# Attention with split-precision values: the value bias moved behind the softmax mean, and the value split done straight from the PSUM bank

## The chip, the cores and the metric

One core of one Trainium2 chip. The metric is the device time of one execution in microseconds, lower is better. Engines: PE (matrix product), DVE (vector), ACT (scalar functions), POOL (GpSimd), SP (issues DMAs).

## The reference

Layer normalisation, causal attention with 16 heads of 64, projection, and a gate (a linear layer with an int4-rounded weight and a low-rank part, through SiLU):

```python
x = L0_attn_x                                   # 4 x 1024 x 128, float32
xn = layernorm(x)
q, k, v = (einsum('bse,hde->bhsd', xn, W) + b[None, :, None, :] for W, b in ((Wq, bq), (Wk, bk), (Wv, bv)))
scores = where(causal, -inf, einsum('bhsd,bhtd->bhst', q, k) / 8)
z = einsum('bhst,bhtd->bhsd', softmax(scores) / 8, v).reshape(b, s, 1024 values laid out as h, s, d)
s = z @ proj
g = silu(xn @ int4(kernel) + bias + (xn @ a) @ b)
return x + s * g
```

The rows of `z` are re-read without moving the heads next to each other: one row of 1024 values is 16 consecutive queries of one head. So a head's output rows are its own, and the 64 value channels are the same for all 16 parts of such a row.

## The kernel before

Work is cut into 32 units: a batch (4) times a pair of heads (8). A unit takes about 30 us in the middle of the run and has 20 slots, ten pieces of at most 512 columns for each of its two heads. `unit_items(u)` lists what belongs to every slot, from the tables `TIMES`, `V_TIMES`, `MAX_AT` and `SPECIAL`; `PRE` stands ahead of unit 0 and `TAIL` behind unit 31. Every engine walks the same list and issues those instructions of each item that are its own, in that order. So the list is the order on each engine, and semaphores tie them together.

Items that the change and the prediction speak of, with the lines of the kernel before:

- `score`: PE multiplies keys by queries into one of two banks (L727, L728), ACT takes exp (L416), POOL clears what lies past the diagonal (L399). `score` n waits on PE for exp n-2.
- `split`: one slot later ACT rounds the probabilities to f16 (`p_hi`, L427) and POOL takes the rest (`p_lo`, L385).
- `pv`: four slots later PE multiplies by the values (L758): `p_hi` by `V1`, `p_hi` by `V2`, `p_lo` by `V1`.
- `max`: PE multiplies queries by keys of the next unit (L777), DVE takes row maxima (L533, L537).
- `qk`, `qk_lo`: queries and keys of the next unit: product (L705 to L707), ACT rounds with the bias (L440), DVE takes the rest (L604).
- `v`, `v_add`, `v1`, `v2`: a value tile of 128 tokens by 512 columns (8 heads). The quad of four units ahead is prepared, two tiles a unit: product in three parts (L705 to L707), DVE scales and adds the bias into the SBUF tile `v_sb` (L614), ACT rounds it to f16 (`V1`, L432), DVE takes the rest (`V2`, L620). An even tile stands at slots 7, 7, 8, 10 and an odd one at 11, 11, 12, 13.
- `zT`, `zT_copy`, `proj`, `out`: PE transposes the means (L806), ACT copies them (L451), PE projects (L812), DVE gates and adds x (L654, L657).
- `stats`, `norm`: normalisation of the next batch on DVE (L566 to L580), in units 3, 11 and 19.

All products that are not scores or `pv` go through a ring of four banks, the turns: `TURNS` lists them in order, and PE waits ahead of every turn until the turn four places earlier has been emptied:

```python
if LAST_TURN[turn]:
    name, before, at = freed(LAST_TURN[turn])
    wait(pe, name, before, at)
```

For `v` the dictionary in `freed` names `v_stored`, which the addition L614 sets. At the start `v_bound` derives `v_scale` from the largest weight and the largest bias (L625 to L640), and scales the bias, which lies in `bv_all` as 1024 columns on each of 128 partitions (L641). DVE and ACT begin only when `consts_loaded` says that the biases have landed.

Of the kernel before, what the change touches and what calls it, by code (L numbers as in the profile page):

```python
# [9 lines left out]
ALU = mybir.AluOpType  # L10
ACT = mybir.ActivationFunctionType
AX = mybir.AxisListType

P = 128
# [60 lines left out]
V_TIMES = [("v", (7, 11)), ("v_add", (7, 11)), ("v1", (8, 12)), ("v2", (10, 13))]  # L75
# [6 lines left out]
def unit_items(u):  # L82
# [30 lines left out]
PRE += [(kind, 0, n) for n in range(2) for kind in ("v", "v_add", "v1", "v2")]  # L113
PRE += [("max", 0, n) for n in range(NMX, 2 * NMX)] + [("w", 1, 0)]
SPECIAL = {
    (0, 0): [(kind, 0, 2) for kind in ("v", "v_add", "v1", "v2")],
    (0, 1): [(kind, 0, 3) for kind in ("v", "v_add", "v1", "v2")],
    (0, 3): [(kind, 0, 4) for kind in ("v", "v_add", "v1", "v2")],
    (0, 4): [(kind, 0, 5) for kind in ("v", "v_add", "v1", "v2")],
    (0, 5): [(kind, 0, 6) for kind in ("v", "v_add", "v1", "v2")] + [("wv", 1, 0)],  # L120
    (0, 6): [(kind, 0, 7) for kind in ("v", "v_add", "v1", "v2")],
# [24 lines left out]
def attention_kernel(nc, x, Wq, bq, Wk, bk, Wv, bv, proj, kern, bias, lora_a, lora_b, out):  # L146
# [3 lines left out]
    bv_row = bv.rearrange("h d -> (h d)").rearrange("(a n) -> a n", a=1)  # L150

    ctx = ExitStack()
    with ctx:
# [15 lines left out]
        bv_all = sb("bv_all", [P, H * D])  # L169
# [8 lines left out]
        v_sb = sb("v_sb", [P, 2, HALF])  # L178
# [65 lines left out]
        v_stored = sem("v_stored", T)  # L244
# [49 lines left out]
        def run(eng, item):  # L294

            for x in PRE + [y for u in range(UNITS) for y in unit_items(u)] + TAIL:
# [7 lines left out]
                 "kmax_ready", "kmax_row_ready", "wv_loaded", "v_max_ready", "gw_step", "gw_ready", "max_seen", "probs_seen",)  # L304
# [6 lines left out]
        def _(sp):  # L311
# [12 lines left out]
            sp.dma_start(bv_all[:, :], bv_row.partition_broadcast(P)).then_inc(s["consts_loaded"], 16)  # L324
# [81 lines left out]
        def _(act):  # L406
            act.wait_ge(s["consts_loaded"], 48)

            def item(kind, u, n):
# [19 lines left out]
                elif kind == "v1":  # L429

                    wait(act, v_stored, u, n + 1)
                    inc(nc.scalar.activation(V1[:, par, n, :, 0:D], by_head(v_sb[:, n % 2, :]), ACT.Copy), v1_ready)  # L432
# [9 lines left out]
                elif kind == "zT_copy":  # L442
# [43 lines left out]
        def _(dve):  # L486
# [73 lines left out]
            def item(kind, u, n):  # L560
# [48 lines left out]
                elif kind == "v_add":  # L609
                    wait(dve, turn_ready["v"], u, n + 1)  # L610

                    wait(dve, v1_ready, u, n + 1 - 2)
                    cols = slice(u % 2 * HALF, (u % 2 + 1) * HALF)
                    inc(nc.vector.scalar_tensor_tensor(out=v_sb[:, n % 2, :], in0=turn_bank(("v", u, n))[:, :],  # L614
                                                       scalar=v_scale[:, 0:1], in1=bv_all[:, cols], op0=ALU.mult,
                                                       op1=ALU.add), v_stored)
                elif kind == "v2":

                    wait(dve, v1_ready, u, n + 1)
                    inc(nc.vector.tensor_tensor(out=V2[:, par, n, :, :], in0=by_head(v_sb[:, n % 2, :]),  # L620
                                                in1=V1[:, par, n, :, 0:D], op=ALU.subtract), v2_ready)
                elif kind == "v_bound" and n == 0:
# [4 lines left out]
                    then(nc.vector.tensor_reduce(v_max[:, 1:2], bv_all[:, :], AX.X, ALU.max,  # L627
# [258 lines left out]
```

## Time and profile before

| what | value |
|---|---|
| median of 3 runs | 1077.93 us (1074.74 to 1077.98) |
| profiled execution, its own time | 1078.81 us |
| its span, first to last instruction | 1077.1 us |
| granted PE clock, mean | 0.975 |
| busy PE / DVE / ACT / POOL | 1005.9 / 932.6 / 904.7 / 810.4 us |
| instructions | 31789 |

Busy time is the sum over an engine's own instructions; PE's ends are modelled, since products are pipelined, so its busy share says less than the gaps between starts. A row of the trace with a bracket tells how long the engine stood idle before the instruction and what released it. Line numbers L... are those of the kernel before.

### The profile page before, as it was taken

The numbers are of one execution on the slowest core, as the hardware profiler recorded it, in microseconds if no ns is written. First come the engines' busy times: TensorE is split into PE (matmuls) and PEld (weight loads), VectorE is DVE, ScalarE is ACT, GpSimd is POOL, SyncE is SP. The second block draws the span as 40 slices with busy tenths as digits, with TensorE's granted clock in tenths as the row PEclk, the third lists the DMA queues.
The fourth block names the chain that finished last, engine by engine and source line by source line (L and its number), as shares of the span: only waits on it lengthen the run. The fifth ranks groups of instructions, "written<-read, shape, count | busy, mean of one in ns | idle before, by whom it ended". The sixth has DMA issues, their size and how long they took to land.

```text
span 1077.1 us, 31789 instructions
## 1 busy us (share of the span) xinstructions
PE 1005.9 (93%) x11585; PEld 811.5 (75%) x11585; DVE 932.6 (87%) x2442; ACT 904.7 (84%) x1843; POOL 810.4 (75%) x1042
## 2 busy tenths in 40 slices
PE   2669998999999998999999999899999999999996
PEld 1447876877888886788878788678888888877785
DVE  5868889899888889888888998998899888888874
ACT  1266997988999998699999999789999999999984
POOL 1036877788888878687877888777888888878895
PEclk9688999999999999899999999999999999999998
DMA  4210222121222221122221211221121222221110
GB/s 115 44 40 7 49 48 44 27 43 24 44 43 63 44 44 22 24 44 43 44 43 27 58 30 38 43 43 41 25 43 25 44 43 43 44 44 36 30 25 5
DMA packets 22138, 42.75 MB, mean 40 GB/s; under 512 B 4816, under 2 KB 17760, under 8 KB 17888
## 3 DMA queue, kind: packets, MB, share of 16 engines
q1 hardware_dynamic: 21984, 40.73, 17.5%
q8 instruction: 92, 1.51, 0.6%
q14 instruction: 62, 0.51, 0.2%
HBM read 4.81 MB, written 2.10 MB: 6 GB/s over the span
## 4 chain that ended last, share of the span: by engine, by line
PE 66%; DVE 23%; issue 5%; ACT 3%; DMA 1%; POOL 0%; SPq 0%; DVEq 0%; ACTq 0%; POOLq 0%
PE bank L758 16%; PE bank L777 12%; PE bank L727 10%; PE bank L728 10%; PE bank L812 5%; DVE mx L537 5%; DVE QB L604 5%; PE bank L705 3%; DVE bank L533 3%; PE bank L707 3%; PE bank L706 3%; PE bank L806 3%; DVE g_den L686 2%; DVE xn L580 2%; DVE g_den L681 1%
## 5 line engine op out<-in xcount | busy, mean ns | idle before, releaser
L385 POOL TENSOR_TENSOR p_lo<-probs,p_hi 128x512 f16<-128x512 f32 (+1 forms) x640 | 681.2, 1068 | 95.7 <-ACT p_hi L427 80.4
L416 ACT ACTIVATE probs<-bank 128x512 f32<-128x512 f32 (+1 forms) x640 | 353.3, 552 | 53.9 <-PE bank L728 43.3
L427 ACT ACTIVATE p_hi<-probs 128x512 f16<-128x512 f32 (+1 forms) x640 | 373.7, 584 | 22.4 <-POOL probs L399 21.7
L758 PEld LDWEIGHTS bank<-V,p_hi 128*128 128x128 f16 x5120 | 251.0, 99 | 137.6 <-issue 92.2
L758 PE MATMUL bank<-V,p_hi 128*128 128x65 f16 (+1 forms) x5120 | 328.1, 196 | 9.4 <-POOL p_lo L385 9.2
L758 PE MATMUL bank<-V,p_lo 128*128 128x65 f16 x2560 | 300.4, 194 | 0.0
L727 PE MATMUL bank<-QA,KA 128*128 128x512 f32 (+3 forms) x768 | 285.8, 381 | 1.2 <-ACT probs L416 1.2
L777 PE MATMUL bank<-KA,QA 128*128 128x512 f32 (+3 forms) x768 | 258.4, 373 | 12.0 <-DVE KA L604 5.2
L728 PE MATMUL bank<-QB,KB 65*128 65x512 f32 (+3 forms) x768 | 268.9, 350 | 0.0
L533 DVE CUSTOM_DVE_ANT_0 bank<-bank,causal 128x128 f32<-128x128 f32 (+3 forms) x512 | 246.6, 496 | 8.1 <-PE bank L777 6.0
L399 POOL TENSOR_SCALAR_AFFINE_SELECT probs<-probs 128x128 f32<-128x128 f32 (+1 forms) x384 | 141.2, 368 | 142.0 <-ACT probs L416 141.4
L758 PEld LDWEIGHTS bank<-V,p_lo 128*128 128x128 f16 x2560 | 239.9, 99 | 0.0
L537 DVE TENSOR_REDUCE mx<-bank 128x1 f32<-128x512 f32 x256 | 172.9, 675 | 2.0 <-PE bank L777 0.2
L777 PEld LDWEIGHTS bank<-KA,QA 128*128 128x128 f32 x768 | 140.3, 193 | 31.9 <-DVE KA L604 6.3
L727 PEld LDWEIGHTS bank<-QA,KA 128*128 128x128 f32 x768 | 149.0, 194 | 12.3 <-ACT probs L416 2.1
L728 PEld LDWEIGHTS bank<-QB,KB 65*128 65x128 f32 x768 | 147.3, 192 | 13.6
L604 DVE SCALAR_TENSOR_TENSOR KA<-bank,b_all,KA 64x512 fp32r<-64x512 f32 x128 | 95.9, 749 | 67.2 <-ACT KA L440 65.9
L604 DVE SCALAR_TENSOR_TENSOR QB<-bank,b_all,QA 64x512 fp32r<-64x512 f32 x128 | 95.2, 743 | 4.7 <-ACT QA L440 3.8
L440 ACT ACTIVATE QA<-bank,b_all 64x512 fp32r<-64x512 f32 x128 | 87.3, 682 | 9.8 <-PE bank L707 6.9
L440 ACT ACTIVATE KA<-bank,b_all 64x512 fp32r<-64x512 f32 x128 | 87.7, 685 | 3.0 <-PE bank L707 1.2
L432 ACT ACTIVATE V<-v_sb 128x512 f16<-128x512 f32 x64 | 40.1, 626 | 38.5 <-DVE v_sb L614 38.5
L533 DVE DVE_READ_ACCUMULATOR2_ANT mx<- 128x1 f32 x512 | 70.8, 138 | 0.1
(106 smaller groups left out, 1158.0 us busy)
## 6 DMA issues: line engine op xcount, KB each, us to landing
QA<-QA SPq DMA_DIRECT2D x32, 512.0 KB, 4.2
KB<-KA SPq DMA_DIRECT2D x32, 512.0 KB, 4.3
x_sb<-in_L_attn_x_dram SPq DMA_DIRECT2D x4, 512.0 KB, 4.4
out_dram<-out_sb SPq DMA_DIRECT2D x32, 64.0 KB, 1.5
QB<-neg_max SPq DMA_DIRECT2D x64, 4.0 KB
w_nat<-in_L_attn_Wq_dram SPq DMA_DIRECT2D x8, 64.0 KB, 2.3
w_nat<-in_L_attn_Wk_dram SPq DMA_DIRECT2D x8, 64.0 KB, 2.6
bv_all<-in_L_attn_bv_dram SPq DMA_DIRECT2D x1, 512.0 KB, 6.1
```

The lines of the kernel that those rows point to most:

```text
L385: inc(pool.tensor_tensor(out=p_lo[:, n % PART_SLOTS, P:P + cols], in0=probs[:, n % SLOTS, 0:cols], in1=p_hi[:, n % PART_SLOTS, P:P + cols] ...
L399: inc(pool.affine_select(out=diag, in_=diag, compare_op=ALU.is_ge, fill=0.0, base=0, pattern=[[0, len(segments)], [1, P]], channel_multipl ...
L416: inc(nc.scalar.activation(probs[:, n % SLOTS, 0:cols], score_ps[n % 2][:, 0:cols], ACT.Exp, scale=1.0 / SCALE), probs_ready)
L427: inc(nc.scalar.activation(p_hi[:, n % PART_SLOTS, P:P + cols], probs[:, n % SLOTS, 0:cols], ACT.Copy), p_hi_ready)
L440: inc(nc.scalar.activation(dst, turn_bank(turn)[h * D:(h + 1) * D, :], ACT.Identity, bias=b_all[:, which, head:head + 1]), hi_ready)
L533: ins = nc.vector.tensor_tensor_reduce(out=ps, in0=ps, in1=causal[:, HALF - keys:HALF], scale=1.0, scalar=LOW, op0=ALU.add, op1=ALU.max, a ...
L537: ins = nc.vector.reduce_max(mx[:, h, col:col + 1], ps, AX.X)
L604: ins = nc.vector.scalar_tensor_tensor(out=lo, in0=turn_bank(("qk", u, n))[h * D:(h + 1) * D, :], scalar=b_all[:, which, u % HP * 2 + h:u ...
L727: mm(dst, KA[:, par, h, keys], QA[:, par, h, queries], start=True, stop=False)
L728: last = mm(dst, KB[:, par, h, keys], QB[:, par, h, queries], start=False, stop=True)
L758: last = mm(dst if v.shape[-1] == D + 1 else dst[:, 0:D], p, v, start=first, stop=x == len(products) - 1 and (j == i or j == i + 1), skip_ ...
L777: inc(mm(ps[:, 0:keys], QA[:, par, h, i * P:(i + 1) * P], KA[:, par, h, key0:key0 + keys], start=True, stop=True), maxes_ready)
```

## The change

The bias leaves the value tiles. Since the weights of a softmax row sum to one, it can be added to the mean: it is now scaled by `v_scale` and by 1/8, lies as 64 values of each head on the partitions (`bv_col`, both halves of the partitions hold the same), and is added by ACT as it copies the transposed means. For this each of the two copy instructions takes one head, not one tile. `v_add` and `v_sb` go. ACT rounds the values straight from the bank, with `v_scale` as its scale, and DVE takes the lower part from the bank, scaled, minus `V1`. The turn of a value tile is freed by `v2_ready`. An even tile now stands at slots 7, 8, 8 (`v`, `v1`, `v2`), an odd one at 10, 11, 11. The broadcast load of the bias (512 KB into SBUF) becomes two strided loads of 4 KB.

```diff
-V_TIMES = [("v", (7, 11)), ("v_add", (7, 11)), ("v1", (8, 12)), ("v2", (10, 13))]
+V_TIMES = [("v", (7, 10)), ("v1", (8, 11)), ("v2", (8, 11))]
...
-PRE += [(kind, 0, n) for n in range(2) for kind in ("v", "v_add", "v1", "v2")]
+PRE += [(kind, 0, n) for n in range(2) for kind in ("v", "v1", "v2")]
...
-            name = {"qk": lo_ready, "v": v_stored, "maxT": neg_max_ready, "zT": zT_copied, "proj": gated,
+            name = {"qk": lo_ready, "v": v2_ready, "maxT": neg_max_ready, "zT": zT_copied, "proj": gated,
...
-            sp.dma_start(bv_all[:, :], bv_row.partition_broadcast(P)).then_inc(s["consts_loaded"], 16)
+            for c in range(2):
+                sp.dma_start(bv_col[c * D:(c + 1) * D, :], bv_cols, allow_slow_non_contiguous=True).then_inc(s["consts_loaded"], 16)
...
                 elif kind == "v1":
-                    wait(act, v_stored, u, n + 1)
-                    inc(nc.scalar.activation(V1[:, par, n, :, 0:D], by_head(v_sb[:, n % 2, :]), ACT.Copy), v1_ready)
+                    wait(act, turn_ready["v"], u, n + 1)
+                    if u == 0 and n == 0:
+                        act.wait_ge(s["v_scaled"], 1)
+                    inc(nc.scalar.activation(V1[:, par, n, :, 0:D], by_head(turn_bank(("v", u, n))[:, :]), ACT.Copy,
+                                             scale=v_scale[:, 0:1]), v1_ready)
...
-                    for tp in range(2):
-                        row = (2 * n + tp) * 16
-                        src = turn_bank(("zT", u, n))[:, tp * 2 * P:(tp + 1) * 2 * P].rearrange("p (h a c) -> p c h a", h=2, c=8)
-                        ins = nc.scalar.copy(zT[:, :, :, row:row + 16], src)
+                    for h in range(2):
+                        head = u % HP * 2 + h
+                        src = turn_bank(("zT", u, n))[:, h * 2 * P:(h + 1) * 2 * P].rearrange("p (t a c) -> p c t a", t=2, c=8)
+                        dst = zT[:, :, h, n * 32:(n + 1) * 32].rearrange("p c (t a) -> p c t a", t=2)
+                        ins = nc.scalar.activation(dst, src, ACT.Identity, bias=bv_col[:, head:head + 1])
...
-                elif kind == "v_add":
-                    wait(dve, turn_ready["v"], u, n + 1)
-                    wait(dve, v1_ready, u, n + 1 - 2)
-                    cols = slice(u % 2 * HALF, (u % 2 + 1) * HALF)
-                    inc(nc.vector.scalar_tensor_tensor(out=v_sb[:, n % 2, :], in0=turn_bank(("v", u, n))[:, :],
-                                                       scalar=v_scale[:, 0:1], in1=bv_all[:, cols], op0=ALU.mult,
-                                                       op1=ALU.add), v_stored)
                 elif kind == "v2":
                     wait(dve, v1_ready, u, n + 1)
-                    inc(nc.vector.tensor_tensor(out=V2[:, par, n, :, :], in0=by_head(v_sb[:, n % 2, :]),
-                                                in1=V1[:, par, n, :, 0:D], op=ALU.subtract), v2_ready)
+                    inc(nc.vector.scalar_tensor_tensor(out=V2[:, par, n, :, :], in0=by_head(turn_bank(("v", u, n))[:, :]),
+                                                       scalar=v_scale[:, 0:1], in1=V1[:, par, n, :, 0:D], op0=ALU.mult,
+                                                       op1=ALU.subtract), v2_ready)
...
-                    then(nc.vector.tensor_scalar(bv_all[:, :], bv_all[:, :], v_scale[:, 0:1], None, ALU.mult))
+                    nc.vector.tensor_scalar(bv_col[:, :], bv_col[:, :], v_scale[:, 0:1], 1.0 / SCALE, ALU.mult, ALU.mult
+                                            ).then_inc(s["v_scaled"], 1)
```

Three places of the order in the loop follow. In these rows a bracket names the semaphores that the instruction waits for; an instruction that takes a bank of the ring waits for the one that frees it.

PE behind an even tile, in slot 9: the third max product of a unit takes that tile's bank.

```order
-L777 MATMUL bank<-KA,QA 128x384 [waits v_stored]
+L777 MATMUL bank<-KA,QA 128x384 [waits v2_ready]
 L777 MATMUL bank<-KA,QA 128x512 [waits maxes_used]
 L727 MATMUL bank<-QA,KA 128x512 [waits probs_ready,max_row1]
 L728 MATMUL bank<-QB,KB 128x512
```

The instruction is the same and in the same place; what it waits for is the subtraction, no longer the addition.

PE from slot 11 to the first max product of slot 12, before (the three products of an odd value tile, two max products, the score of slot 12, a max product):

```order
L705 MATMUL bank<-wvT_hi,xT_hi 128x512 [waits maxes_used]
L706 MATMUL bank<-wvT_lo,xT_hi 128x512
L707 MATMUL bank<-wvT_hi,xT_lo 128x512
L777 MATMUL bank<-KA,QA 128x128 [waits maxes_used]
L777 MATMUL bank<-KA,QA 128x512 [waits maxes_used]
L727 MATMUL bank<-QA,KA 128x128 [waits probs_ready]
L728 MATMUL bank<-QB,KB 128x128
L727 MATMUL bank<-QA,KA 128x256
L728 MATMUL bank<-QB,KB 128x256
L777 MATMUL bank<-KA,QA 128x256 [waits maxes_used]
```

And in the changed kernel, ending with the same max product:

```order
L777 MATMUL bank<-KA,QA 128x128 [waits maxes_used]
L777 MATMUL bank<-KA,QA 128x512 [waits maxes_used]
L727 MATMUL bank<-QA,KA 128x128 [waits probs_ready]
L728 MATMUL bank<-QB,KB 128x128
L727 MATMUL bank<-QA,KA 128x256
L728 MATMUL bank<-QB,KB 128x256
L777 MATMUL bank<-KA,QA 128x256 [waits v2_ready]
```

The value product has moved ahead of the score of slot 11, and the last max product is now the one that takes its bank.

ACT in slots 8 to 11, before, from the rounding of an even tile on:

```order
L432 ACTIVATE V<-v_sb 128x8x64 [waits v_stored]
L416 ACTIVATE probs<-bank 128x384 [waits p_lo_ready,scores_ready]
L427 ACTIVATE p_hi<-probs 128x384 [waits probs_used,masked_ready]
L416 ACTIVATE probs<-bank 128x512 [waits p_lo_ready,scores_ready]
L427 ACTIVATE p_hi<-probs 128x384 [waits probs_used,masked_ready]
L416 ACTIVATE probs<-bank 128x384 [waits p_lo_ready,scores_ready]
L427 ACTIVATE p_hi<-probs 128x512 [waits probs_used,masked_ready]
```

In the changed kernel the same seven instructions, and then the rounding of the odd tile:

```order
L433 ACTIVATE V<-bank,v_scale 128x8x64 [waits v_ready]
L415 ACTIVATE probs<-bank 128x384 [waits p_lo_ready,scores_ready]
L426 ACTIVATE p_hi<-probs 128x384 [waits probs_used,masked_ready]
L415 ACTIVATE probs<-bank 128x512 [waits p_lo_ready,scores_ready]
L426 ACTIVATE p_hi<-probs 128x384 [waits probs_used,masked_ready]
L415 ACTIVATE probs<-bank 128x384 [waits p_lo_ready,scores_ready]
L426 ACTIVATE p_hi<-probs 128x512 [waits probs_used,masked_ready]
L433 ACTIVATE V<-bank,v_scale 128x8x64 [waits v_ready]
```

The rounding of the odd tile stood behind slot 12's exp, rounding and gate before; it now follows the rounding of the probabilities of slot 10, behind the exp of slot 11.

## Rows read from the trace of the kernel before

**Rows 1.** Page, busy us (share of the span) and instructions of each engine.
```profile
PE 1005.9 (93%) x11585; PEld 811.5 (75%) x11585; DVE 932.6 (87%) x2442; ACT 904.7 (84%) x1843; POOL 810.4 (75%) x1042
```

**Rows 2.** Stretches (us): busy us per engine, granted clock, DMA share, GB/s.
```profile
40.00:100.00 60.00, 46.76 (x319) 33.63 (x320) 42.04 (x103) 31.56 (x60) 20.45 (x27) 0.80 0.11 23
...
300.00:400.00 100.00, 99.16 (x1178) 81.17 (x1175) 87.67 (x228) 92.06 (x190) 80.36 (x102) 1.00 0.22 47
```

**Rows 3.** Waits of the whole span: us in total, times, longest.
```profile
ACT V L432 <- DVE v_sb L614: 38.5, 35, 12.0
PEld bank L758 <- POOL p_lo L385: 28.6, 81, 2.8
...
PE bank L777 <- DVE v_sb L614: 1.1, 1, 1.1
```

**Rows 4.** DVE in order of time: start, us, instruction.
```profile
500.85 0.75 DVE L614 SCALAR_TENSOR_TENSOR v_sb<-bank,v_scale,bv_all 128x512 f32<-128x512 f32 x1
...
504.24 0.68 DVE L620 TENSOR_TENSOR V<-v_sb,V 128x512 f16<-128x512 f32 x1
...
531.30 0.75 DVE L614 SCALAR_TENSOR_TENSOR v_sb<-bank,v_scale,bv_all 128x512 f32<-128x512 f32 x1
```

**Rows 5.** ACT in order of time, same unit.
```profile
499.79 0.62 ACT L427 ACTIVATE p_hi<-probs 128x512 f16<-128x512 f32 x1
500.31 0.48 ACT L416 ACTIVATE probs<-bank 128x384 f32<-128x384 f32 x1
500.68 0.63 ACT L427 ACTIVATE p_hi<-probs 128x512 f16<-128x512 f32 x1
501.63 0.63 ACT L432 ACTIVATE V<-v_sb 128x512 f16<-128x512 f32 x1 [0.32 <-DVE v_sb L614]
```

**Rows 6.** PE in order of time, same unit.
```profile
501.65 0.77 PE L777 MATMUL bank<-KA,QA 128*128 128x384 f32 x2
...
503.10 0.42 PE L727 MATMUL bank<-QA,KA 128*128 128x384 f32 x1
503.36 0.34 PE L728 MATMUL bank<-QB,KB 65*128 65x384 f32 x1
...
504.15 0.48 PE L705 MATMUL bank<-wvT_hi,xT_hi 128*128 128x512 f32 x1
...
504.93 0.51 PE L777 MATMUL bank<-KA,QA 128*128 128x128 f32 x2
...
505.74 0.28 PE L777 MATMUL bank<-KA,QA 128*128 128x256 f32 x1
```

**Rows 7.** Groups by form: busy us, mean ns, idle before.
```profile
L604 DVE SCALAR_TENSOR_TENSOR KA<-bank,b_all,KA 64x512 fp32r<-64x512 f32 x128 | 95.9, 749 | 67.2 <-ACT KA L440 65.9
...
L440 ACT ACTIVATE KA<-bank,b_all 64x512 fp32r<-64x512 f32 x128 | 87.7, 685 | 3.0 <-PE bank L707 1.2
...
L614 DVE SCALAR_TENSOR_TENSOR v_sb<-bank,v_scale,bv_all 128x512 f32<-128x512 f32 x64 | 47.6, 744 | 6.7 <-PE bank L707 5.7
...
L464 ACT ACTIVATE xT_hi<-bank 128x512 fp32r<-128x512 f32 x8 | 4.8, 594 | 11.0 <-PE bank L835 11.0
```

**Rows 8.** Chain that ended last, at a new batch: start, us, what.
```profile
426.42 4.81 DVE xn L580 x8
```

**Rows 9.** The same chain at the start.
```profile
4.84 6.14 DMA bv_all<-in_L_attn_bv_dram
...
18.55 1.23 DVE v_max L627
...
30.85 0.77 DVE bv_all L641
```

**Rows 10.** DMA issues: KB each, median us from issue to landing.
```profile
b_all<-in_L_attn_bk_dram SPq DMA_DIRECT2D x1, 4.0 KB, 3.1
```

**Rows 11.** POOL in order of time, same unit.
```profile
504.31 0.77 POOL L399 TENSOR_SCALAR_AFFINE_SELECT probs<-probs 128x128 f32<-128x128 f32 x1
...
505.93 0.29 POOL L399 TENSOR_SCALAR_AFFINE_SELECT probs<-probs 128x128 f32<-128x128 f32 x1
```

More of the change, by code:

```diff
@@ L112 @@
 PRE += [("max", 0, n) for n in range(NMX)] + [("maxT", 0, 0), ("neg_max", 0, 0)]
-PRE += [(kind, 0, n) for n in range(2) for kind in ("v", "v_add", "v1", "v2")]
+PRE += [(kind, 0, n) for n in range(2) for kind in ("v", "v1", "v2")]
 PRE += [("max", 0, n) for n in range(NMX, 2 * NMX)] + [("w", 1, 0)]
 SPECIAL = {
[L116 to L121, printed above, removed]
+    (0, 0): [(kind, 0, 2) for kind in ("v", "v1", "v2")],
+    (0, 1): [(kind, 0, 3) for kind in ("v", "v1", "v2")],
+    (0, 3): [(kind, 0, 4) for kind in ("v", "v1", "v2")],
+    (0, 4): [(kind, 0, 5) for kind in ("v", "v1", "v2")],
+    (0, 5): [(kind, 0, 6) for kind in ("v", "v1", "v2")] + [("wv", 1, 0)],
+    (0, 6): [(kind, 0, 7) for kind in ("v", "v1", "v2")],
     (0, 7): [("kmax", 0, 0)],
@@ L149, in attention_kernel @@
     b_cols = [w.rearrange("h d -> d h") for w in (bq, bk)]
-    bv_row = bv.rearrange("h d -> (h d)").rearrange("(a n) -> a n", a=1)
+    bv_cols = bv.rearrange("h d -> d h")
     ctx = ExitStack()
@@ L168, in attention_kernel @@
         b_all = sb("b_all", [D, 2, H])
-        bv_all = sb("bv_all", [P, H * D])
+        bv_col = sb("bv_col", [P, H])
         pj = sb("pj", [P, HP * E])
@@ L406, in _ @@
         def _(act):
-            act.wait_ge(s["consts_loaded"], 48)
+            act.wait_ge(s["consts_loaded"], 64)
             def item(kind, u, n):
@@ L447, in item @@
                         wait(act, turn_ready["proj"], u, 0)
-                    for tp in range(2):
-                        row = (2 * n + tp) * 16
-                        src = turn_bank(("zT", u, n))[:, tp * 2 * P:(tp + 1) * 2 * P].rearrange("p (h a c) -> p c h a", h=2, c=8)
-                        ins = nc.scalar.copy(zT[:, :, :, row:row + 16], src)
+                    if u == 0 and n == 0:
+                        act.wait_ge(s["v_scaled"], 1)
+                    for h in range(2):
[3 more added lines that the diff above has]
+                        ins = nc.scalar.activation(dst, src, ACT.Identity, bias=bv_col[:, head:head + 1])
                     inc(ins, zT_copied)
@@ L626, in item @@
                                                  ALU.max, apply_absolute_value=True))
-                    then(nc.vector.tensor_reduce(v_max[:, 1:2], bv_all[:, :], AX.X, ALU.max,
+                    then(nc.vector.tensor_reduce(v_max[:, 1:2], bv_col[:, :], AX.X, ALU.max,
                                                  apply_absolute_value=True))
@@ L693, in item @@
                                                            in1=g_den[:, :], op0=ALU.mult, op1=ALU.mult), gT_ready)
-            dve.wait_ge(s["consts_loaded"], 48)
+            dve.wait_ge(s["consts_loaded"], 64)
             run(dve, item)
@@ L804, in item @@
                             for h in range(2):
-                                c = (tp * 2 + h) * P
+                                c = (h * 2 + tp) * P
                                 last = nc.tensor.transpose(ps[:, c:c + P], z[:, h, 2 * n + tp, :], ident[:, :])
```

4 lines of the change are left out of this document (1 added, 3 removed).

## The prediction, made before the changed kernel ran

> **What bounds the kernel now.** I read the page first, then stretches of 100 us, then who waits for whom, then one unit instruction by instruction. The page has PE busy for 93% of the span, DVE for 87, ACT for 84 [rows 1]. By stretches, 300 to 400 us has PE busy 99.16 of 100 us, with DVE at 87.67 and ACT at 92.06. Between 40 and 100 us PE has only 46.76 of 60 [rows 2]. So there are three regimes: a start in which a chain through DVE and ACT sets the pace, a long middle in which PE streams almost without a gap, and three places where a new batch makes PE wait (DVE's xn alone is 4.81 us there [rows 8]). In the middle the additions of two successive even tiles start 30.45 us apart (500.85 and 531.30) [rows 4]: a unit is 30.45 us of nearly gapless PE. An instruction taken from DVE or ACT there gains nothing by itself, and a wait put on PE costs its whole length.
>
> The value tiles hardly make anybody but ACT wait today. PE's max products waited 1.1 us on the addition, once. ACT waited 38.5 us, in 35 places, for the tile that the addition writes [rows 3]. The addition frees the bank early, and the rest of the chain runs on an SBUF copy.
>
> **The change part by part.** In the unit loop the bank of a value tile is now released by the subtraction, which follows ACT's rounding, and not by the addition. The PE instruction that takes this bank next is a max product. I follow one pair in the unit at 497 us.
>
> *Even tile (slot 7).* ACT's last item ahead of the rounding starts at 500.68 and takes 0.63, so ends at 501.31. Then ACT stands idle 0.32 us until the addition is done, and rounds from 501.63 [rows 5]. DVE added from 500.85 for 0.75 us [rows 4], and PE's max product on that bank starts at 501.65, 0.05 us later [rows 6]. In the changed order ACT can round from 501.31 without waiting for DVE. But the bias makes both instructions of the transposed means' copy longer, and they stand ahead of the last keys on ACT. A vector operand is worth 685 against 594 ns between the key rounding and the plain copy of xT, both from a bank to 512 columns [rows 7]. The pair gets twice 0.09 more, and perhaps loses the overlap that its two parts have (ACT rows overlap by 0.11 [rows 5]), say 0.25. So rounding starts at 501.55. It reads a bank with a vector scale: 0.69 us, the key rounding's row; it is done at 502.25. DVE's subtraction with a bank operand and a scalar is the form of L604, 0.75 us [rows 7]; with 0.04 of hand-over on each side PE gets the bank at 503.1. That is **1.4 us** later than 501.65. Bounds: rounding at 501.20 (that overlap kept), 0.60 long, subtraction 0.68, giving 0.9; or zT at its dearest (+0.35) and 0.80 for the subtraction, 1.6. I take 1.3. Queued behind the subtraction on DVE are max 1 to 3 and the gating; PE needs their banks after its own wait, so they cost nothing more. Queued behind the waiting max product on PE is the score of slot 10, for which ACT and POOL then wait.
>
> *Odd tile (slot 10, was 11).* The product moves ahead of the score of slot 11; PE then comes to max 7, the fourth turn after it, by way of that score, max 4 to 6 and the score of slot 12. Today it comes from the one (503.10) to the other (505.74) with the value product (504.15 to 504.93) inside, so without it 2.64 − 0.78 = 1.86 us [rows 6]. In the same time the others must do: that score (from 503.10 to the end of its second product, 503.36 + 0.34, so 0.6 [rows 6]), exp (0.37 from its start to the next row's [rows 5]), rounding of p (0.52 likewise), 0.69, 0.75, and three hand-overs of 0.04, together 3.05. This tie is in ACT's own order: exp of slot 11 stands ahead of the rounding, so ACT cannot be early. PE stands still for 3.05 − 1.86 = 1.2 us; 0.9 to 1.4 with the bounds on the two new instructions. I take 1.1.
>
> So 2.4 us of PE a unit. Against it: the small waits that PE has for DVE now shrink as DVE gets ahead; PE has 0.84 us of gaps in 100 us of the middle [rows 2], 0.26 in a unit. I take 0.3 off: **2.1 us a unit**, 1.3 to 2.9. Loop units 0 to 27 carry value tiles; without unit 0 (start) and 3, 11 and 19 (new batch) 24 are left: +50 us (31 to 70). Units 1, 2, 4 and 5 load further weights, whose transposes take the odd tile's bank ahead of the score of slot 12, some 0.5 us before max 7 would: +2.
>
> *Removed from DVE:* 64 additions at 744 ns, 47.6 us [rows 7]. In the middle PE's 99% covers it: gain nil. Where DVE is late it counts. At each new batch DVE is late by xn [rows 8]; there the addition (0.75) goes, the subtraction comes a little earlier, and the odd tile still costs its 1.1: +0.5 each, **+1.5** (−3 to +5).
>
> *The start.* DVE's first instruction waits for the broadcast of the bias, issued at 4.84, landed 6.14 us later [rows 9]. In its place stand two small strided loads of the form that lands 3.1 us after issue [rows 10]; the second is issued some 0.7 us after the first, so about 8.8: −2.1 to −2.2 (0 if they queue behind earlier transfers, −2.7 at best). The maximum over 1024 values (1.23) falls to 16 columns, of which I take 1.05 off, and the scaling (0.77) likewise, 0.6 off [rows 9]. Two value tiles ahead of the loop lose 0.75 each plus part of ACT's turn: −1.9. In unit 0 six more lose 0.75 each, of which I count 3 of 4.5 us since PE, half clocked at times, also sets the pace: **−8.5** in all (−3 to −12).
>
> *zT in the second half of the unit* gets the same 0.25 us on ACT, at slot 18, where no value tile follows before slot 7 of the next unit; I cost it at nothing, and at 0.25 a unit (6 us) if ACT does not catch up there.
>
> Sum against the profiled execution (1078.81 us, 0.9 above the median of 1077.93): 50 + 2 + 1.5 − 8.5 = +45, so 1124 for it and **1123** for the median, 4.2% slower.
>
> One rule that speaks for the change. POOL's select at 504.31 took 0.77 us where the same form has 0.29, just while DVE subtracted two SBUF tiles from 504.24 [rows 4, 11]. The Trainium skill, SBUF — State Buffer, section Who interferes with whom, says that a VectorE instruction with two SBUF inputs contends with a GpSimd one that reads SBUF, and that one with at most one such input does not. The new subtraction has one. By that rule POOL gets time back, here at most 0.48 us at each tile; the row agrees.
>
> **The rivals.** *The bank is emptied in time* (faster). If rounding and subtraction end before PE comes back, only the start and the DVE relief are left: 1077.9 − 8.5 − 2 = 1067. For it: DVE loses 47.6 us, ACT loses its 38.5 us of waiting. Against it: at the even tile the subtraction would have to end by 501.6 and not 503.1, and ACT's preceding rounding ends at 501.31. It decides where the stall per unit falls under 0.35 us (8.5 over 24).
>
> *Half is absorbed.* PE waits as above, but PE's rows hide slack (ends are modelled) and the second stall is partly the same wait as the first: 0.9 us a unit, 22 + 2 + 1.5 − 8.5 = +17, 1095. For it: the two places are only 4 us apart. Against it: the odd chain starts anew from a PE score.
>
> *POOL relief reaches PE.* PE's weight loads waited 28.6 us in all for POOL [rows 3]; if half goes, 1123 − 14 = 1109. Against it: most of such waits are at the start and at new batches, and 0.48 us of POOL in 30.45 is little.
>
> *The clock gives way.* With more idle time PE's granted clock may fall as between 40 and 100 us, where it is 0.80 at 46.76 of 60 busy; from 300 to 400 it is 1.00 [rows 2]. A mean of 0.97 in the middle would cost 3% of some 900 us, 27 more: 1150. Against it: a stalled unit still has PE busy some 93%, far nearer to the middle than to the start.
>
> **How the numbers follow.** Forecast as above 0.63; half absorbed 0.12; POOL relief 0.07; bank in time 0.10; the clock 0.05; stalls and start cancelling 0.03. The range reaches to the half-absorbed case and above to the forecast's dear end (70 + 4 + 3 − 8.5): 1088 to 1146, which leaves out the faster case, the clock and the cancelling one. A measurement here tells 0.3% from no change: faster 0.10, same 0.03, slower 0.87.
>
> **What would show it.** Right: PE waits at the max products behind the value tiles, with DVE's subtraction as releaser, about 1.3 and 1.1 us, 24 times each and more; units of 32.5 us; DVE and ACT busy shares down in the middle; DVE's first row before 9 us; rounding of about 0.69 and subtraction of about 0.75 us; zT at about 0.47. Wrong: units still 30.45 us long with no PE wait on the values would leave only the gain at the start; PE waits of half the size would point to an ACT that reaches the rounding sooner than its queue suggests.

## The result, and the profile after

The changed kernel takes 1130.18 us, the median of four runs (1128.04 to 1130.61), where the kernel before takes 1077.95: ratio 1.0465 with a 95% interval of 1.0419 to 1.0510 (here and below a ratio is taken over all runs of a kernel and of the kernel before made beside it, not from two medians). The forecast was 1123 us and slower by 4.2%. The profiled execution took 1130.61 us, its span is 1128.9 and the mean granted clock 0.977.

The page's busy times, which answer to [rows 1]:

```profile
PE 1010.6 (90%) x11585; PEld 811.8 (72%) x11585; DVE 881.6 (78%) x2378; ACT 919.5 (81%) x1843; POOL 800.7 (71%) x1042
```

DVE is busy 51.0 us less: 47.6 of it are the removed additions, 3.3 a shorter subtraction (750 ns in the mean where it had 802). ACT is busy 14.8 us more. PE's work is the same, but its share fell from 93% to 90%. The same two stretches as in [rows 2]:

```profile
300.00:400.00 100.00, 92.97 (x1099) 75.37 (x1099) 79.13 (x215) 86.50 (x175) 74.50 (x98) 1.00 0.19 41
40.00:100.00 60.00, 50.95 (x436) 38.46 (x436) 43.96 (x115) 40.75 (x80) 29.61 (x39) 0.87 0.14 30
```

In the middle PE now stands idle for 7.0 of 100 us (0.84 before), and the granted clock is still 1.00. At the start PE does more in the same 60 us than before (50.95 for 46.76): the kernel is ahead there. The waits of the whole span (us in total, times, longest) say for whom PE waits; PEld is PE's loading of weights, which waits along with its products. Where [rows 3] had ACT waiting for the addition's tile, there is now:

```profile
ACT probs L415 <- PE bank L728: 98.8, 162, 3.3
DVE KA L609 <- ACT KA L442: 72.0, 54, 2.5
PEld bank L777 <- DVE V L617: 58.3, 50, 1.6
PE bank L777 <- DVE V L617: 49.9, 49, 1.4
DVE V L617 <- ACT V L433: 46.2, 58, 3.3
...
PE bank L817 <- DVE V L617: 7.2, 5, 1.4
...
DVE stats L571 <- DMA bv_col<-in_L_attn_bv_dram: 3.6, 1, 3.6
```

The chain reads from the fifth line up: DVE's subtraction waits for ACT's rounding 58 times, PE's max product waits for the subtraction 49 times, and ACT's exp then waits for PE's scores, 98.8 us in place of 43.3. This is the same wait in the kernel before:

```profile
ACT probs L416 <- PE bank L728: 43.3, 96, 1.9
```

One unit of the changed kernel in order of time (start, duration, engine, line; the bracket is the idle time ahead and its releaser):

```profile
510.94 0.40 PE L707 MATMUL bank<-wvT_hi,xT_lo 128*128 128x512 f32 x1
...
514.69 0.69 ACT L433 ACTIVATE V<-bank,v_scale 128x512 f16<-128x512 f32 x1
...
515.41 0.75 DVE L617 SCALAR_TENSOR_TENSOR V<-bank,v_scale,V 128x512 f16<-128x512 f32 x1 [0.67 <-ACT V L433]
...
516.22 0.68 PE L777 MATMUL bank<-KA,QA 128*128 128x384 f32 x2 [1.10 <-DVE V L617]
...
518.12 0.39 PE L707 MATMUL bank<-wvT_hi,xT_lo 128*128 128x512 f32 x1
...
519.81 0.68 ACT L433 ACTIVATE V<-bank,v_scale 128x512 f16<-128x512 f32 x1
...
520.52 0.75 DVE L617 SCALAR_TENSOR_TENSOR V<-bank,v_scale,V 128x512 f16<-128x512 f32 x1 [0.70 <-ACT V L433]
...
521.33 0.38 PE L777 MATMUL bank<-KA,QA 128*128 128x256 f32 x1 [0.98 <-DVE V L617]
```

Even tile: its product ends at 511.34 and PE takes the bank again 4.88 us later. The same product of the kernel before ended at 498.06, as this row of its trace has it, and PE came back at 501.65 [rows 6], 3.59 us later:

```profile
497.66 0.40 PE L707 MATMUL bank<-wvT_hi,xT_lo 128*128 128x512 f32 x1
```

So the even stall is 1.29 us. A unit, from one first score product to the next (498.81 to 531.65 around the rows above), is 32.84 us; the same distance was 30.47 before (485.51 to 515.98). Of the 2.37 us more, 1.08 are left for the odd tile.

```profile
498.81 0.39 PE L727 MATMUL bank<-QA,KA 128*128 128x512 f32 x1
...
531.65 0.40 PE L727 MATMUL bank<-QA,KA 128*128 128x512 f32 x1
```

By these distances the two profiled spans differ like this: start up to the first score of unit 1 −11.2; units 1, 2, 4 and 5 +11.2; the 19 plain units from 6 to 27 +44.5; the new batches (units 3, 11, 19) +0.2; unit 20 +1.1; units 28 to 30, which carry no value tile, +5.5; the last unit and what follows it +0.4. The sum is +51.7, and the spans differ by 51.8.

### The profile page after: what moved, and what is told of

The parts are those of the page before. It is cut to its first block, busy times and chain, and to the rows that moved or that the text cites. A ratio compares the mean times of both kernels' runs of the same rounds, so it can differ in the third digit from the quotient of the medians.

```text
span 1128.9 us, 31665 instructions
## 1 busy us (share of the span) xinstructions
PE 1010.6 (90%) x11585; PEld 811.8 (72%) x11585; DVE 881.6 (78%) x2378; ACT 919.5 (81%) x1843; POOL 800.7 (71%) x1042
## 4 chain that ended last, share of the span: by engine, by line
PE 53%; ACT 22%; DVE 12%; issue 11%; POOL 1%; DMA 1%; SPq 0%; ACTq 0%; POOLq 0%; DVEq 0%
PE bank L758 13%; PE bank L777 12%; PE bank L727 8%; PE bank L728 8%; ACT probs L415 5%; ACT KA L442 5%; ACT p_hi L426 4%; DVE V L617 4%; ACT V L433 3%; PE bank L705 3%; PE bank L707 2%; PE bank L706 2%; ACT zT L456 2%; PE bank L806 2%; DVE xn L585 1%
## 5 line engine op out<-in xcount | busy, mean ns | idle before, releaser
L384 POOL TENSOR_TENSOR p_lo<-probs,p_hi 128x512 f16<-128x512 f32 (+1 forms) x640 | 682.1, 1069 | 142.3 <-ACT p_hi L426 123.1
L415 ACT ACTIVATE probs<-bank 128x512 f32<-128x512 f32 (+1 forms) x640 | 355.0, 555 | 107.0 <-PE bank L728 98.8
L777 PE MATMUL bank<-KA,QA 128*128 128x512 f32 (+3 forms) x768 | 263.5, 380 | 57.3 <-DVE V L617 49.9
L398 POOL TENSOR_SCALAR_AFFINE_SELECT probs<-probs 128x128 f32<-128x128 f32 (+1 forms) x384 | 127.0, 331 | 158.8 <-ACT probs L415 156.8
L777 PEld LDWEIGHTS bank<-KA,QA 128*128 128x128 f32 x768 | 136.7, 194 | 80.1 <-DVE V L617 58.3
L609 DVE SCALAR_TENSOR_TENSOR KA<-bank,b_all,KA 64x512 fp32r<-64x512 f32 x128 | 95.8, 749 | 73.3 <-ACT KA L442 72.0
L609 DVE SCALAR_TENSOR_TENSOR QB<-bank,b_all,QA 64x512 fp32r<-64x512 f32 x128 | 95.2, 744 | 4.0 <-ACT QA L442 3.0
L617 DVE SCALAR_TENSOR_TENSOR V<-bank,v_scale,V 128x512 f16<-128x512 f32 x64 | 48.0, 750 | 46.4 <-ACT V L433 46.2
```

Of the source, the lines that this page charges most:

```text
L384: inc(pool.tensor_tensor(out=p_lo[:, n % PART_SLOTS, P:P + cols], in0=probs[:, n % SLOTS, 0:cols], in1=p_hi[:, n % PART_SLOTS, P:P + cols] ...
L398: inc(pool.affine_select(out=diag, in_=diag, compare_op=ALU.is_ge, fill=0.0, base=0, pattern=[[0, len(segments)], [1, P]], channel_multipl ...
L415: inc(nc.scalar.activation(probs[:, n % SLOTS, 0:cols], score_ps[n % 2][:, 0:cols], ACT.Exp, scale=1.0 / SCALE), probs_ready)
L609: ins = nc.vector.scalar_tensor_tensor(out=lo, in0=turn_bank(("qk", u, n))[h * D:(h + 1) * D, :], scalar=b_all[:, which, u % HP * 2 + h:u ...
L777: inc(mm(ps[:, 0:keys], QA[:, par, h, i * P:(i + 1) * P], KA[:, par, h, key0:key0 + keys], start=True, stop=True), maxes_ready)
```

## Experiments

Four explanations were set against one another. **Bank theory** (the prediction's own): PE waits because the value tile's bank is given back later, by as much as rounding and subtraction end after PE's return. **ACT theory**: it is the longer copy of the transposed means that makes ACT late. **Order theory**: what costs is the odd product ahead of the score of slot 11. **Queue theory**, suggested by the second run and put among the expectations only from run 9 on: DVE takes its work in order, so while the subtraction waits for ACT, other banks that DVE would empty stay full too. Unit lengths are medians over units 7 to 26 without the new batches and unit 20, from the profiled runs. The diffs show the lines that matter, `...` marks what is left out.

**1. Rounding and subtraction in their product's slot:** for the even tile one slot earlier, for the odd tile by putting the product one slot later.

```diff
-V_TIMES = [("v", (7, 10)), ("v1", (8, 11)), ("v2", (8, 11))]
+V_TIMES = [("v", (7, 11)), ("v1", (7, 11)), ("v2", (7, 11))]
```

> The changed kernel with its table at v (7, 11), v1 (7, 11), v2 (7, 11): the odd product back at slot 11, and rounding and subtraction directly behind their product on every engine's list. Bank theory (the stall is the time for which product, ACT's rounding and DVE's subtraction hold the bank, less the time until PE's fourth next turn): the even stall falls from 1.3 to about 0.3 us, the odd one from 1.1 to about 0.4, a unit from 32.83 to about 31.2 us, the time to 1087 (1080 to 1095). ACT theory (the longer instructions on ACT set a unit's length): the same instructions, so 1130. Order theory (the odd product ahead of the score of slot 11 costs by itself): only the odd part goes, about 1100.

Measured: 1087.16 us, ratio 1.0086 (1.0049 to 1.0122), unit 31.25. The wait that had 49.9 us has 8.1:

```profile
PE bank L777 <- DVE V L617: 8.1, 30, 0.8
```

Three numbers in a table give back 43 of the 52 us, with every instruction of the change kept. The time is lost in where the work stands, not in the work.

**2. ACT's rounding frees the bank.** The subtraction reads another tile in SBUF, so the kernel leaves out the right lower part of the values.

```diff
-"v": v2_ready,
+"v": v1_ready,
...
-in0=by_head(turn_bank(("v", u, n))[:, :])
+in0=by_head(wv_all[:, 0:QUAD, :].rearrange("p c e -> p (c e)"))
```

> The changed kernel with the bank freed by ACT's rounding; DVE's subtraction takes another SBUF tile in place of the bank, so the lower part of the values is not the right one. Bank theory: 0.81 us (subtraction and hand-over) go from both stalls, which leaves 0.5 and 0.3 us, a unit of about 31.2 us, 1086 (1080 to 1095). ACT theory: 1130, as ACT does the same. Order theory: 1130 or a little less, as the order is the same.

Measured: 1127.23 us, ratio 1.0434 (1.0401 to 1.0468), unit 32.77. The Bank theory missed by 41 us. PE no longer waits for the subtraction, but right behind it:

```profile
510.60 1.67 DVE L617 SCALAR_TENSOR_TENSOR V<-wv_all,v_scale,V 128x512 f16<-128x512 f32 x1 [0.67 <-ACT V L433]
...
512.87 0.50 PE L705 MATMUL bank<-wvT_hi,xT_hi 128*128 128x512 f32 x1 [0.73 <-DVE out_sb L654]
```

DVE stands still 0.67 us for ACT and then works 1.67 us, for with two SBUF inputs the subtraction is longer (1297 ns in the mean, 750 from the bank). The gating behind it (L654) empties the projection's bank too late, and PE waits for that:

```profile
PE bank L705 <- DVE out_sb L654: 17.4, 24, 0.7
```

The edit did two things at once, so it doesn't size the bank's share; it showed that moving the release is not enough while DVE stands in its queue.

**3. The transposed means copied plainly** (as two-head copies; the bias of the values is left out).

```diff
-ins = nc.scalar.activation(dst, src, ACT.Identity, bias=bv_col[:, head:head + 1])
+ins = nc.scalar.copy(dst, src)
```

> The changed kernel with the plain copy of the transposed means, the value bias left out. Bank theory: only the even stall starts earlier, by some 0.15 to 0.25 us, 4 to 7 us in all: 1124 to 1126. ACT theory: 128 instructions get about 0.1 us shorter, 13 us, and the overlap of the pairs comes back: 1110 to 1117.

Measured: 1127.38 us, ratio 1.0452 (1.0410 to 1.0495), unit 32.65, 0.19 less. That is above both expectations, and far nearer to the Bank theory's. The ACT theory falls as an account of the whole: the copy is about a tenth of the loss.

**4. The bias moved, and nothing else:** the tile of the kernel before, with its slots and its addition's place (now only a scaling), the small bias loads, the bias in the transposed means.

```diff
-inc(nc.vector.scalar_tensor_tensor(out=v_sb[:, n % 2, :], in0=turn_bank(("v", u, n))[:, :],
-                                   scalar=v_scale[:, 0:1], in1=bv_all[:, cols], op0=ALU.mult,
-                                   op1=ALU.add), v_stored)
+inc(nc.vector.tensor_scalar(v_sb[:, n % 2, :], turn_bank(("v", u, n))[:, :], v_scale[:, 0:1], None,
+                            ALU.mult), v_stored)
...
```

> The kernel before with the bias moved alone: bias added to the transposed means, small loads of the bias, but DVE still moves the tile to SBUF (scaled, without bias) in the place of the addition, and rounding and subtraction read that copy, at the slots of before. Bank theory: no stall, units of 30.45 us, and of the start's gain the load, the maximum and the scaling: 1072 to 1076. ACT theory: the longer copy of the means costs 0.2 us a unit: 1079 to 1083.

Measured: 1083.36 us, ratio 1.0024 (0.9996 to 1.0052). The start is 5.3 us shorter (first score of unit 1 at 96.60 for 101.90), but the unit is 0.19 longer (30.66). In the profile the plain units and units 1, 2, 4 and 5 give back 3.9 us so, and units 28 to 30 another 4.3. This is what the ACT theory expected of this run (1079 to 1083), and the Bank theory's 1072 to 1076 was missed: the longer copy costs its 0.2 us also where no bank waits for it. In the medians PE comes to the third max product 3.81 us after the even product here, 3.62 in the kernel before. So the first half of the change gains nothing measurable by itself; nearly all of the loss is in the second.

**5 and 6. The two tiles apart.** Run 5 moves only the even tile's rounding and subtraction one slot earlier, run 6 only the odd product back to slot 11.

```diff
 run 5
+V_TIMES = [("v", (7, 10)), ("v1", (7, 11)), ("v2", (7, 11))]
...
 run 6
+V_TIMES = [("v", (7, 11)), ("v1", (8, 11)), ("v2", (8, 11))]
```

> The changed kernel with the even tile's rounding and subtraction one slot earlier (7 in place of 8); the odd tile is left as it was. Bank theory: the even stall shrinks as in the run with all of it earlier, where PE came back to the bank 3.98 us after the product and not 4.87, so 0.9 us a unit goes and the odd stall stays: unit 31.94 us, time 1130 - 25 x 0.9 = 1107 (1102 to 1112). Order theory (what costs is the odd product ahead of the score of slot 11): nothing changes, 1130 (1126 to 1132).

> The changed kernel with the odd product alone moved back from slot 10 to 11, its rounding and subtraction as they were; the even tile is left. Bank theory: only the odd stall shrinks, by what the early run gained (32.84 - 31.25 = 1.59 us a unit) less the even part (0.9), so 0.7 us a unit: 32.15 us, time 1130 - 25 x 0.7 = 1113 (1108 to 1118). Order theory: the whole gain comes from here, 1087 to 1092.

Measured: 1111.89 us, ratio 1.0319 (1.0245 to 1.0393), unit 32.02 for run 5; 1110.14, 1.0295 (1.0234 to 1.0356), 32.06 for run 6. Each takes about half off the total wait, as these rows of run 5 and of run 6 have it:

```profile
PE bank L777 <- DVE V L617: 28.2, 48, 1.4
```

```profile
PE bank L777 <- DVE V L617: 30.1, 32, 1.1
```

The units are 0.82 and 0.78 shorter than the changed kernel's, together 1.60; run 1, which does both, is 1.59 shorter. Both times lie in what was expected, run 5 at its upper end. The two stalls are separate and add up. In run 5 rounding starts 2.46 us after the product's end in place of 3.35, and PE returns 3.98 us after it in place of 4.88 (medians): the 0.9 goes through undiminished. In run 6 DVE stands longer for ACT at the odd tile than in the changed kernel (1.18 us for 0.70), and the unit is still 0.78 shorter: at this tile it is the bank that PE pays for, not DVE's queue.

**7. The changed order with the kernel before's release.** The kernel before, with products, addition and rounding in the changed slots and the subtraction in 10 and 12; DVE's addition frees the bank.

```diff
-V_TIMES = [("v", (7, 11)), ("v_add", (7, 11)), ("v1", (8, 12)), ("v2", (10, 13))]
+V_TIMES = [("v", (7, 10)), ("v_add", (7, 10)), ("v1", (8, 11)), ("v2", (10, 12))]
```

> The kernel before with the products, the addition, the rounding and the subtraction in the slots that the changed kernel uses (odd product and addition at 10, rounding at 8 and 11, subtraction at 10 and 12), and nothing else changed: DVE's addition still frees the bank. Bank theory: the order costs nothing while the bank is freed by the addition, 1078 (1074 to 1083). Order theory: the earlier product and what follows it is the cost, 1110 to 1130.

Measured: 1090.44 us, ratio 1.0110 (1.0046 to 1.0173), unit 31.00. Between the theories, nearer to the Bank theory, but its 1078 was missed: the order costs 0.53 us a unit here. One row of its waits is new against the kernel before:

```profile
PEld bank L705 <- DVE mx L537: 8.3, 20, 0.5
```

These are the gate's products (L705 has them too), as in this row:

```profile
575.09 0.33 PE L705 MATMUL bank<-xT_hi,gw_hi 128*128 128x128 f32 x1 [0.32 <-DVE mx L537]
```

With the odd product ahead of max 4, the gate's bank is that of max 4, and DVE, which still has its additions, has not read it yet. PE's idle time there is 0.3 of the 0.53 us; the rest shows in no wait. In the changed kernel no such row is left: PE has just stood still at max 7, one turn ahead. So the order has a price of its own, but it is not what the changed kernel pays.

**8. Product, rounding and subtraction in one slot,** 10 and 13, where the bank's next user comes later.

```diff
+V_TIMES = [("v", (10, 13)), ("v1", (10, 13)), ("v2", (10, 13))]
```

> The changed kernel with product, rounding and subtraction of the even tile all in slot 10 and of the odd tile all in slot 13, so that rounding follows the product at once on ACT. Bank theory: the bank is then free about 1.57 us after the product (0.04 + 0.69 + 0.04 + 0.75 and hand-over, as the odd tile of the early run has it), and PE comes back to it some 1.8 us after the product, so no stall is left: the unit is that of the kernel before plus 0.19 for the longer copy of the transposed means, 30.5 to 30.7 us; time 1078 - 11 (start) + 25 x 0.1 to 0.2 = 1066 to 1073, below both kernels. Order theory: ACT's or DVE's work now stands where exp is waited for, 1095 or more.

Measured: 1127.93 us, ratio 1.0461 (1.0396 to 1.0526), unit 32.38. A plain miss, 55 us above what was expected. The bank's own stall did go down, but here is what took its place:

```profile
DVE V L617 <- ACT V L433: 81.9, 61, 3.9
...
PE bank L800 <- DVE mx L547: 35.2, 54, 2.2
...
PE bank L777 <- DVE V L617: 4.7, 20, 0.6
```

With the subtraction directly behind the product, DVE stands still 81.9 us in all for ACT (46.2 in the changed kernel), about 1.3 us at each tile, ahead of maxima that it could take. It does not catch up before the unit's end, where PE transposes the maxima (L800) and now waits 35.2 us. This is the Queue theory's cost with little of the value bank in it.

**9 and 10. Slots 8 and 12, with the subtraction a slot later or at once.** Here the bank's next user comes two scores later, and the two runs differ only in where DVE's subtraction stands.

```diff
 run 9
+V_TIMES = [("v", (8, 12)), ("v1", (8, 12)), ("v2", (9, 13))]
...
 run 10
+V_TIMES = [("v", (8, 12)), ("v1", (8, 12)), ("v2", (8, 12))]
```

> The changed kernel with the even product and its rounding in slot 8 and its subtraction in slot 9, the odd product and rounding in slot 12 and its subtraction in slot 13. The bank's next user now comes after two further scores, some 2.6 to 3.3 us after the product against 1.57 needed, and ahead of the subtraction DVE has an output tile and a maximum to do while ACT rounds. Bank theory alone and Queue theory (what also costs is that DVE stands behind ACT in its own list) both say: no stall left, a unit of 30.5 to 30.8 us (before's 30.47 and 0.19 for the longer copy of the transposed means), 1078 - 11 + 24 x 0.05 to 0.3 = 1068 to 1075. Order theory: 1090 or more.

> As the run with slots 8 and 12, but the subtractions stand in DVE's list right behind the products, in slots 8 and 12, so DVE stands still until ACT has rounded, ahead of work that it could do. The bank's next user is as late as there. Bank theory alone: the same time, within 3 us. Queue theory: DVE loses about 1 us at each of the two tiles, and of the 2.64 us that it lost so in a unit of the run with slots 10 and 13 some 1.3 came out at PE; in the like share 0.5 to 1.0 us a unit here, 1083 to 1100.

Measured: 1094.63 us, ratio 1.0139 (1.0096 to 1.0183), unit 31.21 for run 9; 1113.21, 1.0313 (1.0269 to 1.0357), 31.99 for run 10. The waits, first of run 9, then of run 10:

```profile
PE bank L777 <- issue: 14.8, 28, 3.1
...
DVE V L617 <- ACT V L433: 10.4, 6, 3.3
...
PE bank L777 <- DVE out_sb L654: 7.1, 27, 0.5
```

```profile
DVE V L617 <- ACT V L433: 54.6, 61, 4.1
...
PE bank L777 <- DVE out_sb L654: 27.6, 27, 1.1
```

In neither does a loop unit wait at the values' bank: PE comes back 3.09 and 2.34 us after the two products in run 9, and the subtraction starts 2.10 and 0.88 us after them. Yet 0.78 us a unit lie between the runs, inside the Queue theory's 0.5 to 1.0: a DVE that waits for ACT lets the projection's bank stand. That pair is the cleanest evidence for it. The absolute times of both were missed, run 9's by 20 us. Run 9 shows what the place costs besides. The product inserted behind the projection brings the projection's bank round one turn sooner, so PE waits for the gating (7.1 us above). With no value product ahead of it in slot 7, PE comes to max 0 earlier and stands 14.8 us in all, 28 times. The profile names no releaser ("issue"), but the kernel has max 0 wait for the lower part of the first keys, and in all 28 places DVE's instruction for it (L609) ends 0.10 us before PE starts. Three of these waits lie in the new batches (units 3, 11, 19: 3.08, 1.65 and 3.10 us; the kernel before waits 0.82, 2.39 and 0.83 there). They are the greater part of what makes those three units 5.9 us dearer in all than in the kernel before.

**11. The even tile of run 9, the odd tile of run 1.**

```diff
+V_TIMES = [("v", (8, 11)), ("v1", (8, 11)), ("v2", (9, 11))]
```

> The even tile as in the run with slots 8 and 12 (product and rounding in slot 8, subtraction in 9), the odd tile as in the run with all of it earlier (all in slot 11, where the bank came back 1.57 us after the product and the stall was small, 0.2 us a unit by difference). Bank theory and Queue theory: 30.8 to 31.0 us a unit, 1073 to 1080.

Measured: 1102.82 us, ratio 1.0236 (1.0191 to 1.0281), unit 31.65. It misses the expected 1073 to 1080 by 23 us, and most of that is what run 9 had missed too. Against run 9's unit it is 0.44 us more, and this row shows where 0.3 of these lie:

```profile
310.56 0.33 PE L705 MATMUL bank<-xT_hi,gw_hi 128*128 128x128 f32 x1 [0.28 <-DVE V L617]
```

With the odd tile in slot 11 the gate takes its bank next, and waits for it, here as in run 1 (0.27 us in its row). I had put the odd tile's cost at 0.2 us, by taking the even tile's remainder from the whole; that was too low by half.

**12. Each way where it pays.** The first eight value tiles, needed by units 0 to 3, go the changed way; all later ones go the way of the kernel before.

```diff
+"v": v_stored if u else v2_ready,
...
+elif kind == "v1" and u:
...
+if u < QUAD:
+    ins = nc.scalar.activation(dst, src, ACT.Identity, bias=bv_col[:, head:head + 1])
+else:
+    ins = nc.scalar.copy(dst, src)
```

In the first two places `u` counts the quads of value tiles, in the third the units. Later tiles are rounded from `v_sb` and have the bias in them, so their means are copied plainly.

> Each way where it pays: the first eight value tiles, which serve units 0 to 3, go the changed way (rounded from the bank, bias added to the transposed means of units 0 to 3), and all later tiles go the way of the kernel before, in its slots, with the addition of the bias freeing the bank (transposed means copied plainly); the small bias loads serve the start, and the broadcast of the bias, loaded last and scaled in unit 0, serves the rest. Bank theory: the loop's units are those of the kernel before, 30.47 us (0.2 more in units 1 to 3), and the start's gain stays, 101.90 - 90.69 = 11.2 us less some 1 us for the two tiles of unit 0 that again cost an addition and for the scaling: 1078 - 10 + 0.6 = 1069 (1066 to 1072), ratio about 0.991. If what ACT and DVE save at the start is taken back later by any other wait, no better than 1076.

Measured: 1068.38 us, ratio 0.9896 (0.9858 to 0.9934), expected 1069 and 0.991. The unit is 30.49 us and the first score of unit 1 stands at 91.25, 10.6 us earlier than in the kernel before. PE is gapless again in the middle:

```profile
300.00:400.00 100.00, 99.14 (x1184) 80.82 (x1183) 90.31 (x238) 91.14 (x189) 83.28 (x107) 1.00 0.20 43
```

This is the best version found, 1.0% below the kernel before.

## Why the prediction came out as it did

- **The even stall** was forecast at 1.3 us and measured 1.29. Rounding took 0.69 us as taken, the subtraction 0.75. Run 5 shows that it is the time up to the rounding's start that sets it. PE is idle at the bank for 1.10 of the 1.29; the other 0.19 is PE coming later, as in run 4, where no value bank waits.
- **The odd stall** was forecast at 1.1 and comes out at 1.08 by difference (PE's own idle row has 0.98, with modelled ends). Run 6 shows it separate from the even one.
- **The 0.3 us a unit taken off** for other waits that should shrink did not appear: the unit grew by the full 2.37 and not by 2.1. This term was wrong: PE's idle time away from the value banks stayed at 0.3 us a unit (gaps over 0.1 us in units 7 to 26: 0.29 before, 0.28 after). Over 24 units the missing 0.27 is 6.5 us. That the forecast's +45 came within 7 us of the +51.8 is in part cancellation: the 24 units took 4.9 more than forecast, units 28 to 30 took 5.5 and the last unit 0.4, while the start took 2.7 less and the new batches 1.3 less.
- **Units 1, 2, 4 and 5** got +2 us for the transposes of the weights. PE does wait there (7.2 us, five times, longest 1.4), but units 4 and 5 grew by 2.42 us, 0.05 more than others: the wait takes the place of max 7's and is not added. Unit 2 grew by 4.0, and the extra 1.6 us go with the clock: from 148.3 to 151.7 us the granted clock stood at 0.50, the lower level of 1.2 GHz, which the kernel before has nowhere in that unit. PE had stood idle 1.10 us at 141.54 and 1.43 at 146.65 for DVE's subtraction; units 1, 4 and 5 have the same two waits and kept 1.00.
- **New batches:** +1.5 forecast, +0.2 measured (+1.3 with unit 20, which follows one). The +0.2 rests on one unit of the kernel before: its unit 11 took 39.98 us, 3.5 more than its unit 19, with a wait of 2.39 us at max 0 in place of 0.83 and the granted clock at 0.50 for 6.8 us in place of 3.4. Runs 4 and 12 have one such long unit too, at 19 (40.0 and 40.1 us). In the changed kernel units 3 and 19 grew by 1.5 and 1.1, and unit 11 is 2.4 shorter. So the +0.2 says little of the change: two of the three grew by more than the 0.5 forecast for each.
- **The start:** −8.5 forecast, −11.2 measured. DVE's first statistics started at 8.89 us in place of 11.01, as worked out, and the maximum of the biases took 0.17 us. What was set too low is unit 0: ahead of the loop the terms add up to 5.7 us, and the first score came 5.1 earlier (45.42 for 50.57), but unit 0 itself got 6.1 us shorter in place of 3. The chain's row of the bias load and DVE's row of that maximum, for [rows 9]:

```profile
5.87 3.00 DMA bv_col<-in_L_attn_bv_dram
```

```profile
16.43 0.17 DVE L625 TENSOR_REDUCE v_max<-bv_col 128x1 f32<-128x16 f32 x1
```

- **Units 28 to 30** were costed at nothing and took 5.5 us more in this profile. They carry no value tile, but they carry the longer copies, and the profiles part by these. The four kernels that copy the means plainly there (the kernel before, runs 3, 7 and 12) take 88.1 to 88.2 us for the three units; the ten that add the bias (the changed kernel and all other runs) take 91.4 to 93.8. Run 3, which differs from the changed kernel in the copies alone, has 88.1 and the changed kernel 93.6. So the step that failed here is the term for the transposed means, which the prediction priced only through the even value tile and put at nothing elsewhere. Two waits of PE make up most of it in the changed kernel: 2.11 us in unit 28 behind the slow DVE instruction of the last section, and 1.49 in unit 30 for DVE's lower part of the queries, after which the granted clock stood at 0.50 for 3.4 us. How the copies lead to such waits is not shown.
- **"Queued behind the subtraction on DVE ... they cost nothing more."** In the changed kernel this holds, as PE's idle time away from the value banks did not grow. As a rule it is wrong: runs 8 and 10 lost 1.2 and 0.8 us a unit by just that queue.
- **The transposed means** were given 0.25 us a pair. The pair took 0.83 us (0.47 each in the mean), 0.19 more than the 0.64 of the kernel before, and its removal (run 3) gave 0.19 a unit. Run 4 shows that this is on the path in the kernel before too, where no value bank waits.
- **The rivals.** The bank emptied in time: refuted by 49 waits. Half absorbed: refuted, the stalls came out at full size. The clock: 1.00 in the middle, refuted but for the stretch in unit 2. POOL's relief: real but off the path. POOL's select fell from 368 to 331 ns in the mean (141.2 to 127.0 us in all) and PE's products still wait for DVE. The prediction drew on the Trainium skill, SBUF — State Buffer, section Who interferes with whom, and the runs agree with it both ways: beside the subtraction with one SBUF input POOL's select got shorter, and run 2's subtraction with two SBUF inputs grew to 1297 ns, while POOL's select beside it took 0.87 us where the form's mean in the changed kernel is 406 ns:

```profile
511.67 0.87 POOL L398 TENSOR_SCALAR_AFFINE_SELECT probs<-probs 128x256 f32<-128x256 f32 x1
```

## What to carry to other kernels

When an edit removes an instruction that is also the one that gives a buffer back, cost the new giver first: find where it stands in its engine's queue, who must finish ahead of it, and when the next taker comes. Here 47.6 us of vector work were removed and two stalls of 1.1 to 1.3 us a unit put on the engine that had no idle time. On an engine that takes its list in order a wait is paid by everything behind it (0.78 us a unit between runs 9 and 10), so place the waiting instruction where its input is already done, not merely where its result is not yet needed. And a copy that looks superfluous can be the cheapest way to free a bank, as the addition of 0.74 us was here; use the shorter path only in the stage where the removed work sets the pace.

## What the hardware showed that was not expected

The bias operand costs time although no instruction is added. Each copy of the transposed means grew from 375 to 470 ns and the pair from 0.64 to 0.83 us, and the unit by 0.19 us both ways it was tried (taken away in run 3, put in alone in run 4), though ACT is idle 8% of the middle in the kernel before [rows 2].

Single DVE instructions sometimes take far longer than their form. In the changed kernel's unit 28 a comparison of four columns with four took 2.89, where its 64 instances have 257 ns in the mean with this one among them; PE's transposes of the maxima wait 2.11 us for it in that unit and 0.37 in the next:

```profile
1020.22 2.89 DVE L547 TENSOR_TENSOR mx<-mx 128x4 f32<-128x4 f32 x1
```

The only DMA packet between 1015 and 1025 us is one of 0.02 MB on the queue that the page calls instruction:

```profile
q8 instruction: 1, 0.02, 0.9%
```

The kernel before has one such instruction too (7.06 us at 1058.55, a gate denominator of L681). That the packet is the cause was not tested.
